# A transformer block on eight cores: which engine issues the first loads, in which order, and when GpSimd zeroes the padding

## The chip, the cores and the metric

One Trainium2 chip. The kernel runs on 8 cores, each with its own batch element of 256 rows, its own copy of the weights in DRAM, and no exchange between cores. The metric is the device time in microseconds of the slowest core, from launch to the last output byte. Cores 0 to 3 are one die, cores 4 to 7 the other.

## The reference

What is computed, cut to its order (`x` is 256 x 256 for each core, `ctx` is 77 x 256, 16 heads of width 16):

```python
x = x + L0_xattn(layernorm(x), ctx, mask0)   # cross attention, self attention, gelu FFN, each with residual and layernorm
x = x + L0_ffn(layernorm(x))                 # fp8-rounded x times fp8-rounded weight
x = x + L1_xattn(layernorm(x), ctx, ctx, mask1)
x = x + L1_ffn(layernorm(x))                 # 8 experts, the best 2 of a softmax router
```

The part around the change is its very beginning:

```python
z = layernorm(x)
q = z @ cq_w + cq_b ;  k = ctx @ ck_w + ck_b ;  v = ctx @ cv_w + cv_b
scores = einsum('bqhd,bkhd->bhqk', q, k) / 4 + mask0
```

## The kernel before, in words

Every engine runs a program of its own, written by hand in the order of one list, SCHEDULE, and they meet only in semaphores. All work is split in two streams (s = 0, 1): two tiles of 128 rows, or two halves of the heads. TensorE writes each product into the next of three PSUM banks of its stream (`ring`), and ScalarE or VectorE reads it out.

SCHEDULE begins with ("ctx",), the layernorm 0 (stats, aggr, rstd, norm), ("z_t", 0) and the phases of attention 0: ("k", 0), ("q", 0), ("ks", 0, 0), ("qs", 0, ..), ("mx", 0, ..). Of these:

- "ctx": TensorE transposes the context (L1100); it waits for the constants, which hold the identity, and for the context. Ahead of it stand 12 products on the constant tile `busy` (L1064, function keep_up), which need no load and only keep TensorE at work. ScalarE copies the result to `ctx_t` (L544) and then rounds the selectors `sel`, `sel_mask` and `sel_max` from the constants (L548 to L553). At the end of this phase ScalarE waits for the columns `col` (the biases).
- stats, aggr (L756 to L764): VectorE, once x has landed in `X`. rstd (L474): GpSimd raises the variance to the power -0.5. Under "rstd" VectorE first casts two selectors from the constants (L770); under "norm" it then writes the normalized `Z` (L780).
- "z_t": TensorE runs 6 more products on `busy` in the first bank and transposes `Z` (L1112); ScalarE (L568) and VectorE (L794) read the two tiles out to `feat`. VectorE then scales `mask_rows` (L798), once the mask has landed.
- "k": TensorE multiplies `ctx_t` by the weights ck, "q": `feat` by cq (both L1074). It waits for each weight by function weights_of. ScalarE rounds the mask (L578) and writes q_hi (L584), VectorE q_lo (L833).
- "ks", "qs" (L1155 to L1167) spread the heads by the selectors; "mx" (L1195) is the first product of scores. "vproj" takes cv.

Loads: SyncE (SP) issues x, constants, context and columns, waits until GpSimd has zeroed `mask_rows`, and then issues the mask, cv (load_weights(2), L425), the rows (1.4 MB, read by all partitions), the further weights, and the small late constants. ScalarE (ACT) issues the weights ck and cq (L533) as its first two instructions, ahead of its table load and its first activation (L536). SP and ACT have a DMA queue each (q1 and q10 in the page).

GpSimd sets the constant tiles at the start (L455 to L465). The padding tile `mpad`, which VectorE fills in part at "negmax" (L873, L877) and TensorE then transposes whole, it zeroes only under the "norm" of layernorm 0 (L496), behind rstd 0 and ahead of its wait for the rows.

Of the kernel before, what the change touches and what calls it, by code (L numbers as in the profile page):

```python
# [10 lines left out]
F32 = mybir.dt.float32  # L11
# [29 lines left out]
STREAMS = (0, 1)  # L41
# [10 lines left out]
W_COLS = {}  # L52
W_GROUPS = []
# [206 lines left out]
def build(nc, x, ctx_in, mask0, mask1, mask1_t, weights, w8_t, cols, rows, router_t, router_b, b_experts,  # L260
          constants, out):
    ex = ExitStack()
    with ex:
# [6 lines left out]
        w = sb("w", [P, W_TOTAL])  # L270
# [8 lines left out]
        col = sb("col", [P, NCOL])  # L279
# [135 lines left out]
        @block.sync  # L415
        def _(eng):
            c = Counter(sems)
            eng.dma_start(X[:, :, :], x.rearrange("(t p) d -> p t d", p=P)).then_inc(x_in, 16)
            eng.dma_start(const[:, :], constants).then_inc(const_in, 16)
            eng.dma_start(ctx_raw[:, :], ctx_in).then_inc(ctx_in_sem, 16)  # L420
            eng.dma_start(col[:, :], cols).then_inc(col_in, 16)

            def load_weights(g):
                a, b, first = W_GROUPS[g]
                eng.dma_start(w[:, a:b], weights[:, first:first + b - a]).then_inc(w_in[g], 16)  # L425

            eng.wait_ge(preset, PRESET_MASK)
            eng.dma_start(mask_rows[MASK_HI_ROW:MASK_LO_ROW + 1:MASK_LO_ROW, 0:NK], mask0.partition_broadcast(2)).then_inc(mask0_in, 16)
            load_weights(2)
            eng.dma_start(row[:, :, :].rearrange("p r d -> p (r d)"), rows.partition_broadcast(P)).then_inc(row_in, 16)  # L430
            for g in range(3, 8):
                load_weights(g)
            for dst, src in ((m8_words[:, :, :], mask1.rearrange("(t p) w -> p t w", p=P)), (m8t_words[:, :], mask1_t),
                             (w8_raw[:, :, :], w8_t.rearrange("(k p) f -> p k f", p=P)),
                             (rb[:, :], router_b.partition_broadcast(P)), (b_ex[:, :], b_experts)):
                eng.dma_start(dst, src).then_inc(late_in, 16)
            for g in range(8, len(W_GROUPS)):
                if g == W_COLS["ex0"][2]:
                    eng.wait_ge(ffn_lo_ready, SPLITS)
                load_weights(g)  # L440
            eng.dma_start(wr[:, :, :], router_t.rearrange("(k p) e -> p k e", p=P)).then_inc(w_in[-1], 16)

            for s in STREAMS:
                if c.unread(s, ("expert", 3)):
                    eng.wait_ge(*c.reader(s, ("expert", 3)))
                eng.dma_start(out[tile(s), :], X[:, s, :]).then_inc(c.counted("stored", s, 16), 16)
            for s in STREAMS:
                if c.news("stored", s, 16):
                    eng.wait_ge(sems["stored"][s], 16)

        @block.gpsimd
        def _(eng):
            g = nc.gpsimd
            c = Counter(sems)
            g.memset(busy[:, :].bitcast(F32), 1.0).then_inc(preset, 1)  # L455
            g.memset(mask_rows[:, :], 0.0).then_inc(preset, 1)
            g.memset(table_in[:, :], 0.0).then_inc(preset, 1)
            g.memset(sel[:, :, :, :].bitcast(F32), 0.0).then_inc(preset, 1)
            g.memset(sel_mask[:, :].bitcast(F32), 0.0).then_inc(preset, 1)
            g.memset(half_neg[:, :], -0.5).then_inc(preset, 1)  # L460
            g.memset(ctx_t[:, :, NK:NKP], 0.0).then_inc(preset, 1)
            for s in STREAMS:
                g.memset(Vx_01[s][:, :, :, HD:HD + 1], 1.0).then_inc(preset, 1)
                g.memset(Vx_2[s][:, :, :, HD:HD + 1], 1.0).then_inc(preset, 1)
            g.memset(bias_qk[:, :, NK:NKP].bitcast(F32), 0.0).then_inc(preset, 1)  # L465
            eng.wait_ge(preset, PRESET_POWER)
            for ph in SCHEDULE:
                n = ph[1] if ph[0] in ("rstd", "norm") else None
                if ph[0] == "rstd":

                    for s in STREAMS:
                        if c.news("var_ready", s, n + 1):
                            eng.wait_ge(sems["var_ready"][s], n + 1)
                    g.tensor_tensor(rstd[:, :], ve[:, :], half_neg[:, :], ALU.pow).then_inc(rstd_ready, 1)  # L474
                if ph[0] == "x_copy":

                    for s in STREAMS:
                        eng.wait_ge(x_rounded, s + 1)
                        g.tensor_tensor(feat_lo[:, :, tile(s)], feat[:, :, tile(s)], feat_hi[:, :, tile(s)].bitcast(F32), ALU.subtract).then_inc(x_split, 1)
                if ph == ("negmax", 2, 0):  # L480

                    for s in STREAMS:
                        if c.news("negmax_ready", s, 5):
                            eng.wait_ge(sems["negmax_ready"][s], 5)
                    for i in range(SPLITS):
                        eng.wait_ge(ex_hi_ready, i + 1)
                        g.tensor_tensor(w_lo[:, split_cols(i)], w[:, split_cols(i, SPLIT_FIRST)], w_hi[:, split_cols(i)].bitcast(F32),  # L487
                                        ALU.subtract).then_inc(ex_lo_ready, 1)
                if ph[0] != "norm":
                    continue  # L490
                for s in STREAMS:
                    if n == 0:
                        if s == 0:

                            for t in STREAMS:
                                g.memset(mpad[t][:, :, :, :].bitcast(F32), 0.0).then_inc(preset, 1)  # L496
                            eng.wait_ge(row_in, 16)

                            g.tensor_tensor(row[:, R_E1, :], row[:, R_E1, :], row[:, R_SOB, :], ALU.add).then_inc(rows_ready, 1)
                            g.tensor_tensor(row[:, R_E2, :], row[:, R_E2, :], row[:, R_FOB, :], ALU.add).then_inc(rows_ready, 1)  # L500

                        if c.news("z_ready", s, Z_COUNT[n]):
                            eng.wait_ge(sems["z_ready"][s], Z_COUNT[n])
                        g.tensor_tensor(R[:, s, :], Z[:, s, :], row[:, R_COB, :], ALU.add).then_inc(c.counted("resid_ready", s), 1)
                        g.tensor_tensor(X[:, s, :], X[:, s, :], row[:, R_E3, :], ALU.add).then_inc(c.counted("x_biased", s), 1)
                    elif n in (1, 2):

                        if n == 1 and s == 0:
                            eng.wait_ge(rows_ready, 2)
                        if c.unread(s, ("oproj", ATT_OF_NORM[n])):  # L510
                            eng.wait_ge(*c.reader(s, ("oproj", ATT_OF_NORM[n])))
                        g.tensor_tensor(R[:, s, :], Z[:, s, :], row[:, R_G1 if n == 1 else R_G2, :], ALU.mult).then_inc(c.counted("pool_step", s), 1)
                        eng.wait_ge(*c.own(s))
                        g.tensor_tensor(R[:, s, :], R[:, s, :], row[:, R_E1 if n == 1 else R_E2, :], ALU.add).then_inc(c.counted("resid_ready", s), 1)
                        if n == 1 and s == 1:

                            for i in range(SPLITS):
                                eng.wait_ge(ffn_hi_ready, i + 1)
                                g.tensor_tensor(w_lo[:, split_cols(i)], w[:, split_cols(i, SPLIT_FIRST)], w_hi[:, split_cols(i)].bitcast(F32),  # L519
                                                ALU.subtract).then_inc(ffn_lo_ready, 1)  # L520
                    elif n in (4, 5):

                        if c.news("z_ready", s, Z_COUNT[n]):
                            eng.wait_ge(sems["z_ready"][s], Z_COUNT[n])
                        g.tensor_tensor(X[:, s, :], X[:, s, :], row[:, R_FFB if n == 4 else R_LOB, :], ALU.add).then_inc(c.counted("x_biased", s), 1)

        @block.scalar
        def _(eng):
            a_ = nc.scalar
            c = Counter(sems)  # L530
            for g in (W_COLS["ck"][2], W_COLS["cq"][2]):
                a, b, first = W_GROUPS[g]
                eng.dma_start(w[:, a:b], weights[:, first:first + b - a]).then_inc(w_in[g], 16)  # L533
            eng.wait_ge(preset, PRESET_TABLE)

            a_.activation(table_out[:, 0:1], table_in[:, 0:1], ACT.Exp)  # L536
            for ph in SCHEDULE:
                name = ph[0]
                if name == "ctx":
# [896 lines left out]
```

## Time and profile before

| | us |
|---|---|
| median of 3 runs (lowest, highest) | 150.69 (150.63, 150.92) |
| the profiled execution's own time | 149.77 |
| its span on the slowest core (all cores) | 147.6 (144.3 to 147.6) |
| PE busy on that core | 132.9 (90%) |
| DVE, ACT, POOL busy | 83.5, 63.2, 43.2 |

The profiled execution is 0.92 us faster than the median, and its span lies 2.2 us under its own time: start and end of the launch are not in the span. PE is the busiest engine in nearly every slice of the span; only in slices 2 and 3 (3.7 to 11 us, of 3.69 us each) does its row show a gap: "7059998...". In the same place the row of the DMA engines stands at 9. All times below are counted from the start of a core's span.

### The profile page before, as it was taken

How to read it: one execution, taken by the hardware profiler on the slowest of the kernel's cores; microseconds unless marked ns; L12 is line 12 of the kernel's file. 1: busy time of each engine (PE TensorE's matmuls, PEld its weight loads, DVE VectorE, ACT ScalarE, POOL GpSimd, SP SyncE). 2: the span in 40 equal slices, each digit the busy share in tenths (PEclk: the TensorE clock that was granted, in tenths of full speed). 3: DMA queues.
4: the chain of work that ended last, by engine and by line, in shares of the span. 5: the costliest groups of instructions: out<-in, count | busy, mean ns of one | idle time of the engine just before them, and what ended most of it. 6: DMA issues, size and time to landing. Idle time of an engine off the chain costs nothing. (4 is left out here: it accounts for less than half of the span.)

```text
span 147.6 us, 2682 instructions; the slowest of 8 cores (144.3 to 147.6 us)
## 1 busy us (share of the span) xinstructions
PE 132.9 (90%) x1013; PEld 108.7 (74%) x1013; DVE 83.5 (57%) x275; ACT 63.2 (43%) x146; POOL 43.2 (29%) x61
## 2 busy tenths in 40 slices
PE   7059998899998988999989998999999899999990
PEld 7059997479877856657979997989786558887770
DVE  2073277253432998733384999636267705569743
ACT  4033445859256326693334621576331582040100
POOL 7040900001799600000170001323204992130000
PEclk9999999999999999999999999689999999999999
DMA  3999999300000078000000000000000000000002
GB/s 74 190 360 305 357 308 302 123 0 7 0 0 0 0 238 333 5 4 0 0 0 4 0 0 0 2 0 4 0 0 2 4 0 0 0 4 0 0 0 71
DMA packets 3888, 9.96 MB, mean 67 GB/s; under 512 B 1231, under 2 KB 2212, under 8 KB 3236
## 3 DMA queue, kind: packets, MB, share of 16 engines
q1 hardware_dynamic: 3588, 9.27, 18.6%
q10 hardware_dynamic: 288, 0.52, 2.0%
q8 instruction: 8, 0.13, 0.4%
q14 instruction: 4, 0.03, 0.1%
HBM read 9.53 MB, written 0.26 MB: 66 GB/s over the span
## 5 line engine op out<-in xcount | busy, mean ns | idle before, releaser
L1064 PE MATMUL ring<-busy 128*128 128x256 f32 x179 | 30.5, 316 | 1.7 <-POOL busy L455 1.1
L1064 PEld LDWEIGHTS ring<-busy 128*128 128x128 f32 x179 | 25.8, 210 | 2.8 <-POOL busy L455 1.1
L474 POOL TENSOR_TENSOR rstd<-ve,half_neg 128x2 f32<-128x2 f32 x7 | 4.9, 700 | 70.5 <-DVE ve L764 70.5
L628 ACT ACTIVATE probs<-ring 77x512 f32<-77x512 f32 (+1 forms) x32 | 16.6, 605 | 7.2 <-PE ring L1234 7.2
L487 POOL TENSOR_TENSOR w_lo<-w,w_hi 128x512 fp32r<-128x512 f32 x8 | 10.0, 1286 | 8.2 <-DVE mpad L877 8.2
L859 DVE TENSOR_REDUCE mxv<-ring 128x2 f32<-128x512 f32 x16 | 9.9, 682 | 3.8 <-PE ring L1198 3.8
L1167 PE MATMUL ring<-q_lo,sel 128*128 128x256 f32 (+1 forms) x48 | 9.3, 290 | 1.2 <-DVE q_lo L833 1.2
L584 ACT ACTIVATE q_hi<-ring,col 128x256 fp32r<-128x256 f32 (+1 forms) x12 | 4.9, 423 | 12.4 <-PE ring L1074 12.3
L833 DVE SCALAR_TENSOR_TENSOR q_lo<-ring,col,q_hi 128x256 fp32r<-128x256 f32 (+1 forms) x12 | 4.8, 418 | 9.1 <-ACT q_hi L584 9.1
L519 POOL TENSOR_TENSOR w_lo<-w,w_hi 128x512 fp32r<-128x512 f32 x8 | 9.9, 1285 | 0.0
L1162 PE MATMUL ring<-q_hi,sel 128*128 128x256 f32 (+1 forms) x48 | 9.3, 292 | 0.2 <-ACT q_hi L584 0.2
L893 DVE RECIPROCAL recip<-ring 128x8 f32<-128x8 f32 x12 | 2.4, 205 | 12.0 <-PE ring L1257 11.9
L1167 PEld LDWEIGHTS ring<-q_lo,sel 128*128 128x128 f32 x48 | 7.0, 189 | 2.1 <-DVE q_lo L833 2.1
L1085 PE MATMUL obank<-probs,Vx 77*17 77x256 f32 (+1 forms) x128 | 8.4, 382 | 0.2 <-ACT probs L628 0.2
L1074 PE MATMUL ring<-feat,w 128*128 128x256 f32 x32 | 8.5, 417 | 0.0
L1032 DVE SCALAR_TENSOR_TENSOR X<-ring,scr,X 128x256 f32<-128x256 f32 x16 | 6.7, 476 | 3.0 <-PE ring L1357 2.8
L856 DVE TENSOR_REDUCE mxv<-ring 128x4 f32<-128x308 f32 x16 | 6.8, 472 | 2.3 <-PE ring L1195 2.2
L1226 PE MATMUL ring<-Qs,Ks 64*77 64x256 f32 (+1 forms) x64 | 7.3, 304 | 0.5 <-ACT probs L628 0.5
L1162 PEld LDWEIGHTS ring<-q_hi,sel 128*128 128x128 f32 x48 | 7.1, 189 | 0.8 <-ACT q_hi L584 0.4
L1074 PEld LDWEIGHTS ring<-feat,w 128*128 128x128 f32 x32 | 6.5, 213 | 1.3 <-issue 0.2
L1226 PEld LDWEIGHTS ring<-Qs,Ks 64*77 64x77 f32 (+1 forms) x64 | 4.3, 164 | 3.7 <-issue 3.5
L1234 PE MATMUL ring<-max_t,sel_max 64*77 64x256 f32 (+1 forms) x64 | 6.6, 280 | 0.3 <-DVE max_t L883 0.3
(185 smaller groups left out, 284.5 us busy)
## 6 DMA issues: line engine op xcount, KB each, us to landing
w<-in_weights SPq DMA_DIRECT2D x4, 1024.0 KB, 11.1
w<-in_weights SPq DMA_DIRECT2D x2, 768.0 KB, 13.3
row<-in_rows SPq DMA_DIRECT2D x1, 1408.0 KB, 10.8
w<-in_weights SPq DMA_DIRECT2D x4, 256.0 KB, 11.9
w<-in_weights ACTq DMA_DIRECT2D x2, 256.0 KB, 7.1
X<-in_x SPq DMA_DIRECT2D x1, 256.0 KB, 6.3
w_raw<-in_w_t SPq DMA_DIRECT2D x1, 256.0 KB
out<-X SPq DMA_DIRECT2D x2, 128.0 KB, 1.8
```

Source lines behind the costliest of these rows:

```text
L487: g.tensor_tensor(w_lo[:, split_cols(i)], w[:, split_cols(i, SPLIT_FIRST)], w_hi[:, split_cols(i)].bitcast(F32), ALU.subtract).then_inc(ex ...
L519: g.tensor_tensor(w_lo[:, split_cols(i)], w[:, split_cols(i, SPLIT_FIRST)], w_hi[:, split_cols(i)].bitcast(F32), ALU.subtract).then_inc(ff ...
L628: a_.activation(probs[s][0:np_, 2 * (gb % 2) + row_half(s, k), :], b[0:np_, :], ACT.Exp, scale=QSCALE).then_inc(c.counted("act_read", s), 1)
L856: ins = v.tensor_reduce(mxv[s][:, :, j, p, :], scores[:, :, :, 0:NK], AX.X, ALU.max)
L859: ins = v.tensor_reduce(mxv[s][:, :, hp // 2, p, hp % 2], b[:, :].rearrange("p (t k) -> p t k", t=TT), AX.X, ALU.max)
L1032: v.scalar_tensor_tensor(X[:, s, :], b[:, h * D:(h + 1) * D], scr[s][:, 7, j:j + 1], X[:, s, :], ALU.mult, ALU.add).then_inc(c.counted("dv ...
L1064: mm(b[:, 0:2 * P], busy[:, 0:P], busy[:, :], start=True, stop=True)
L1074: last = mm(o, left(k), right(k), start=first and k == 0, stop=end and k == n - 1)
L1085: last = mm(obank[j][32 * g:32 * g + HD + 1, s * S:(s + 1) * S], Vx[a][s][0:np_, t, 4 * j + g, :], src, start=t == 0 and s == 0, stop=t == ...
L1162: mm(b[:, j * wide:(j + 1) * wide], sel[:, 2 * key, hp, :], q_hi[s][:, int(key), 0:wide], start=first and j == 0, stop=True, skip_group_ch ...
L1167: last = mm(b[:, j * wide:(j + 1) * wide], sel[:, 2 * key + 1, hp, :], q_lo[s][:, int(key), 0:wide], start=False, stop=True, skip_group_ch ...
L1226: mm(b[0:np_, h * S:(h + 1) * S], Ks[a][s][rows, 2 * j + h, t * P:t * P + np_], Qs[s][rows, 2 * j + h, :], start=a != 2 and h == 0, stop=T ...
```

## The change

SyncE issues x, constants, context, and then the weights ck and cq, which ScalarE issued before. The columns leave SyncE's list; ScalarE issues them after its first activation, behind a wait for x. GpSimd zeroes `mpad` with its other tiles at the start instead of under "norm" of layernorm 0. Counts on the semaphore `preset` stay: 12 for the pads and 14 in all.

```diff
@@ sync
             eng.dma_start(ctx_raw[:, :], ctx_in).then_inc(ctx_in_sem, 16)
-            eng.dma_start(col[:, :], cols).then_inc(col_in, 16)
             def load_weights(g):
...
+            load_weights(W_COLS["ck"][2])
+            load_weights(W_COLS["cq"][2])
             eng.wait_ge(preset, PRESET_MASK)
@@ gpsimd
             g.memset(bias_qk[:, :, NK:NKP].bitcast(F32), 0.0).then_inc(preset, 1)
+            for t in STREAMS:
+                g.memset(mpad[t][:, :, :, :].bitcast(F32), 0.0).then_inc(preset, 1)
             eng.wait_ge(preset, PRESET_POWER)
...
                         if s == 0:
-                            for t in STREAMS:
-                                g.memset(mpad[t][:, :, :, :].bitcast(F32), 0.0).then_inc(preset, 1)
                             eng.wait_ge(row_in, 16)
@@ scalar
-            for g in (W_COLS["ck"][2], W_COLS["cq"][2]):
-                a, b, first = W_GROUPS[g]
-                eng.dma_start(w[:, a:b], weights[:, first:first + b - a]).then_inc(w_in[g], 16)
             eng.wait_ge(preset, PRESET_TABLE)
             a_.activation(table_out[:, 0:1], table_in[:, 0:1], ACT.Exp)
+            eng.wait_ge(x_in, 16)
+            eng.dma_start(col[:, :], cols).then_inc(col_in, 16)
```

## Rows read from the trace of the kernel before

**Rows 1.** Span and mean granted clock of three of the eight cores.

```profile
core 0: 144.7 us, clock 1.000
core 4: 147.6 us, clock 0.998
core 6: 147.6 us, clock 0.988
```

**Rows 2.** L1195 on cores 0, 4, 6: count, ns min/median/max, first and last start us.

```profile
L1195 PE MATMUL ring<-Ks,Qs x64: 279/280/302, 18.5 to 110.5; 64*128 64x78 f32 x64
L1195 PE MATMUL ring<-Ks,Qs x64: 279/280/302, 21.3 to 113.4; 64*128 64x78 f32 x64
L1195 PE MATMUL ring<-Ks,Qs x64: 279/280/302, 20.2 to 113.4; 64*128 64x78 f32 x64
```

**Rows 3.** Timeline of core 6, PE: start us, us, instructions [idle before, releaser].

```profile
9.16 0.49 PE L1100 MATMUL ring<-const,ctx_raw 77*128 77x77 f32 x2 [5.13 <-DMA ctx_raw<-in_ctx]
...
10.81 1.06 PE L1112 MATMUL ring<-const,Z 128*128 128x128 f32 x4
11.66 1.83 PE L1074 MATMUL ring<-ctx_t,w 128*128 128x78 f32 x8
13.29 2.82 PE L1074 MATMUL ring<-feat,w 128*128 128x256 f32 x8
```

**Rows 4.** Timeline of core 6, DVE and POOL, 7 to 11 us.

```profile
7.05 0.75 DVE L756 BATCH_NORM_STATS2 stats<-X 128x6 f32<-128x256 f32 x2 [5.10 <-DMA X<-in_x]
8.39 0.70 POOL L474 TENSOR_TENSOR rstd<-ve,half_neg 128x2 f32<-128x2 f32 x1 [5.03 <-DVE ve L764]
8.96 1.33 DVE L770 CAST sel<-const 128x256 fp32r<-128x256 f32 x2 [0.75 <-DMA const<-in_constants]
9.03 0.99 POOL L496 MEMSET mpad<- 128x512 f32 x2
10.22 0.73 DVE L780 TENSOR_SCALAR Z<-X,mv,rstd 128x256 f32<-128x256 f32 x2
```

**Rows 5.** Issues of core 6: KB each, median us from issue to landing.

```profile
w<-in_weights ACTq DMA_DIRECT2D x2, 256.0 KB, 7.1
X<-in_x SPq DMA_DIRECT2D x1, 256.0 KB, 6.3
out<-X SPq DMA_DIRECT2D x2, 128.0 KB, 1.8
col<-in_cols SPq DMA_DIRECT2D x1, 17.5 KB, 7.3
```

**Rows 6.** Core 6 by stretch: engines busy, granted clock, DMA share, GB/s at the end.

```profile
0.00:4.30 4.30, 2.93 (x12) 2.64 (x12) 0.97 (x2) 1.49 (x2) 2.83 (x16) 1.00 0.50 104
0.00:7.10 7.10, 2.93 (x12) 2.64 (x12) 1.02 (x3) 1.49 (x2) 2.83 (x16) 1.00 0.64 127
0.00:9.00 9.00, 2.93 (x12) 2.64 (x12) 2.17 (x11) 1.49 (x2) 3.44 (x17) 1.00 0.72 171
...
28.00:32.00 4.00, 3.85 (x47) 2.16 (x40) 1.44 (x8) 2.58 (x7) 0.00 (x0) 1.00 0.01 3
```

**Rows 7.** Timeline of core 0: the same steps of PE and DVE.

```profile
8.81 0.49 PE L1100 MATMUL ring<-const,ctx_raw 77*128 77x77 f32 x2 [4.79 <-DMA ctx_raw<-in_ctx]
...
12.52 1.93 PE L1074 MATMUL ring<-feat,w 128*128 128x256 f32 x8
8.51 0.43 DVE L770 CAST sel<-const 128x256 fp32r<-128x256 f32 x2 [0.37 <-DMA const<-in_constants]
...
9.05 1.35 DVE L780 TENSOR_SCALAR Z<-X,mv,rstd 128x256 f32<-128x256 f32 x2
```

**Rows 8.** Timeline of core 7: x and context.

```profile
4.95 0.75 DVE L756 BATCH_NORM_STATS2 stats<-X 128x6 f32<-128x256 f32 x2 [3.00 <-DMA X<-in_x]
8.24 0.49 PE L1100 MATMUL ring<-const,ctx_raw 77*128 77x77 f32 x2 [4.20 <-DMA ctx_raw<-in_ctx]
```

**Rows 9.** Timeline of core 6: ScalarE's first work behind its wait for the columns.

```profile
11.54 0.38 ACT L568 ACTIVATE feat<-ring 128x256 f32<-128x256 f32 x1 [0.72 <-PE ring L1112]
```

## The prediction, made before the changed kernel was run

> **What bounds the kernel now.** I read the cores' spans first, then on each core the start of L1195, the first product of scores, then the timeline up to there. The spans [rows 1] differ by 2.9 us between cores 0 and 6; L1195 starts at 18.5 on core 0, 21.3 on core 4 and 20.2 on core 6 [rows 2]. Taking one from the other, core 0 needs 126.2 us from there to its end, core 4 126.3, core 6 127.4 (core 6 has the lower clock of the three, 0.988 against 1.000 and 0.998 [rows 1]). So a core's rest is 126.2 to 127.4 whatever its start was, and a start that comes earlier is carried to the end nearly whole. That is the lever of this change: it touches only the first 21 us.
>
> What sets L1195? On core 6 TensorE stands idle for 5.13 us until the context has landed at 9.16, does two transposes and six products on `busy`, and transposes Z at 10.81, 1.65 us later; products for k start at 11.66 and for q at 13.29, with no gap between [rows 3]. Core 0 has the same with the context at 8.81 [rows 7]. The other branch to the transposes is x: landed at 7.05, rstd done at 9.09 (8.39 and 0.70), Z written from 10.22, first half ready at about 10.6 [rows 4], just in time for 10.81. So two branches arrive almost together: the context plus 1.65, and x through VectorE. The path is the arrival of x, constants and context; a gain in one branch alone would be lost in the other.
>
> **Why they arrive late.** On core 6 x is 256 KB, issued first, and landed 6.3 us after its issue; the two weights that ScalarE issued beside it took 7.1 in the median [rows 5]. By 7.1 us the core's DMA engines had moved 127 x 7.1 = 900 KB [rows 6]. That is x and the two weights (768) and some more. So x came when both queues' first loads were through, not after its own 256 KB. The context stands behind x (256) and constants (69) and is 77 KB: 402 KB. It was usable at 9.16, when 171 x 9 = 1540 KB had been moved [rows 6], of which 512 were ck and cq and the rest loads behind it on SP's queue: the slowest DMA engines lag the mean. All loads up to the context in both queues are 914 KB, so they were 914 / 1540 = 0.59 of what was moved.
>
> **Part 1: ck and cq behind the context on SP's queue.** This removes 512 KB ahead of or beside x, constants and context. My estimate: the landed share stays 0.59, so the context (402 KB) is there when 402 / 0.59 = 680 KB have been moved. The core moved 104 x 4.3 = 447 KB by 4.3 us and 900 by 7.1 [rows 6], so between them 680 lie at 4.3 + 2.8 x (680 - 447) / (900 - 447) = 5.7. Small packets go first now (x in 1 KB rows, constants in 0.5 KB rows, where the weights had 2 KB rows), so I add 0.3: context at 6.0, 3.15 earlier than 9.16. Bounds: if the context lags by as many KB as before, 1540 - 914 = 626, it is there at 402 + 626 = 1028 KB, by the rate between 7.1 and 9 us ((1540 - 900) / 1.9 = 337) at 7.5, 1.7 earlier; if it lags by nothing, at 402 / 104 = 3.9, but then x bounds. For x: 256 / 0.59 = 434 KB, which is 4.2, and with the same 0.3 4.5. The lower bound is the output's store, 128 KB in 1.8 us from issue with nothing beside it [rows 5], so 0.74 + 1.8 and as much again for the second half, under 4.3; the upper one is core 7, where x landed at 4.95 with the weights beside it [rows 8].
>
> Then VectorE and GpSimd: from x to the end of rstd 9.09 - 7.05 = 2.04, so 6.55, and Z's first half 0.5 later, 7.05. TensorE: 6.0 + 1.65 = 7.65 for the transposes of Z, against 10.81: -3.15. The context's branch is late now, by 0.6. The constants are read by VectorE's casts ahead of Z: 325 / 0.59 = 550 KB, at 5.0 and with the addition 5.3, before the variance is done (rstd starts 1.34 after x [rows 4], so at 5.8), so the casts, which take 0.43 on core 0 [rows 7], are through before rstd's end at 6.55.
>
> What is late next is the weights, since each load moved behind others: ck is complete with 658 KB, by the same share at 1115 KB, that is 7.1 + 215 / 337 = 7.7; cq with 914 KB at 1550, 9.0. Their readers come at 7.65 + 0.85 = 8.5 and 8.5 + 1.63 = 10.1 (steps of [rows 3]). Cover of 0.8 and 1.1 us, so nothing is charged; if it is gone, the excess is the cost one for one. SP has two issues more and one less ahead of the mask, cv and the rows. The mask is 0.6 KB behind cq, so there at 9.0 to 9.3; its reader on VectorE (L798) stands right behind the read of Z, about 9.1: 0 to 0.2 late, beside TensorE's q products, which hide it for 2.8 us (L1155 behind them is the first to need it). cv is read behind L1195 only. The later weights are the same bytes in the same queue, all in by 28 us, where the DMA share is 0.01 [rows 6]; and core 0, which reaches L1195 2.8 us before core 4, has no longer rest [rows 1, 2], so they bound neither. I charge nothing.
>
> **Part 2: the columns.** ScalarE's table load stood behind its two issues and now comes sooner, with nobody waiting for it. Then it waits for x, at 4.5, and issues the columns, 0.45. Behind this wait in ScalarE's queue stand the copy of ctx_t and the selectors, which can't start before the context at 6.0, so the wait itself costs nothing; TensorE's k waits for ctx_t, but only behind Z's transposes. The columns land between 1.8 (the store) and 7.3 us (the columns before, behind three loads) after an issue at 4.6 [rows 5]: 6.4 to 11.9. I take 3.5, nearer the store, since nothing stands ahead of them in q10: 8.1. ScalarE reads Z out behind its wait for them, at 11.54 before [rows 9], wanted at 8.4 after; q needs that at 10.1, and it takes 0.38. So columns up to about 9.6 are free.
>
> **Part 3: the padding.** On core 6 the memset pair (9.03 to 10.02) lies over the casts, which take 1.33 instead of core 0's 0.43; on core 0 it lies over Z, which takes 1.35 instead of core 6's 0.73 [rows 4, 7]. So it costs VectorE 0.6 to 0.9 us. It now runs behind the other tiles: GpSimd's busy time stands at 2.83 both by 4.3 and by 7.1 us, VectorE's at 0.97 and 1.02 [rows 6], so the 1.0 us end by 5.3 at the latest, and rstd is wanted at 5.8: cost nothing. In the kernel before this cost was mostly covered by the six products on `busy`; after, it would have made Z's branch 7.7 to 7.9, equal to TensorE's. So alone it is worth 0 to 0.3, and it keeps the gain of part 1.
>
> **Sum.** Core 6: L1195 from 20.2 to 17.05, span 147.6 - 3.15 = 144.45. Core 4 gains as much or 0.3 more, since there TensorE waited for Z. The profiled execution would be 149.77 - 3.15 = 146.6, and the median 150.69 - 3.15, which is **147.5 us**.
>
> **The rivals.**
> - The context keeps its lag in KB, or the queue with x alone isn't faster than two: context at 7.5 or, as on core 7, where x landed 2 us earlier than on core 6 and the context still came only at 8.24 [rows 8], later. Gain 0.9 to 1.7: 149.0 to 149.8, say 149.3. For it: core 7. Against it: there the 512 KB lay beside it. In sentences of their own: the Trainium skill (DMA: Bandwidth & Descriptors, Issuing engines are not separate DMA queues) states that DMAs of several engines interleave on the same 16 DMA engines and that issuing on more engines saves only the time to issue. Read for the issue alone this would make the move worth nothing or one issue's loss; that the load of the other queue is interleaved with x is what the two landings of [rows 5] agree with. 15%.
> - The clock. On core 0 the eight q products take 1.93 us, on core 6 2.82 [rows 3, 7], at the same recorded clock of 1.00 [rows 6], so core 6 reached 2.4 GHz later, from 1.2, and core 4 later still: from the context to L1195 core 0 takes 9.7, core 6 11.0. Where it rises is drawn anew on each core. If a core with a late context now draws 1.3 more and the 127.4, span 145.7, median 148.8. 12%.
> - Less lag: context and x both 1 us earlier than I take; Z bounds. 146.4. 8%.
> - **Slower: the columns come late.** One mechanism at one place: ScalarE's read of Z stands behind col_in. If the columns take as long as before, 7.3 after their issue at 4.6, they land at 11.9; q then starts at 12.3 or more, and k's q_hi too; against 13.29 before this is still a gain. To be slower they must land past 13 us, 8.4 from issue. That would be if their completion waited for the mask, cv (256 KB) and the rows (1408 KB) on the other queue too: 914 + 1664 = 2578 KB, moved at 9 + (2578 - 1540) / 337 = 12.1, with the lag of 626 KB at 13.9. Then ScalarE's read ends at 14.3, q starts 1.0 later than before: 151.7. Against it: the columns went through in 7.3 with all of 914 KB at their side [rows 5]. The Trainium skill (DMA: Bandwidth & Descriptors, Queues, rings and completion order) states that a completion lands only after every earlier write of that DMA engine, across its queues; which of the rows' writes are earlier than the columns' is what it leaves to the traffic, and by it the 13.9 would be possible. 6%.
> - The change doesn't do what it says: the arrival is set by something other than the order (the start of all cores' loads at once), the context comes at 9 as before: 150.7. 4%.
>
> **How the numbers follow.** Forecast 55%, rivals as given. Faster by over 0.2% (0.3 us, about what a measurement of this kernel can tell from no change): 55 + 15 + 12 + 8 = 90%, of which I leave 2 to the unknown: 0.88. Within: 0.05. Slower: 0.07. The range takes in the late context's middle and the clock above, and less lag below: 146.2 to 149.4.
>
> **What would show it.** Context's transposes (L1100) at 5.5 to 6.5 on the late cores, x's stats at 4.2 to 4.8, Z's transposes 1.65 after L1100, casts 0.43 and Z 0.73 on all cores, L1195 at 16 to 18.5, no idle time ahead of the k and q products for a weight, and none of ScalarE's ahead of L568 beyond TensorE's. From L1195 to the end 126.2 to 127.4 as before. It is wrong if L1100 comes after 7.5, if L568 has a DMA as releaser and q starts late, or if the rest after L1195 grows.

## The result and the profile after

The change makes the kernel slower: 159.28 us median of 4 runs (157.51 to 159.77) against 150.81 (150.63 to 151.79) of the kernel before beside it. The ratio is 1.053, 95% interval 1.043 to 1.062. The forecast was 147.5. The execution profiled took 157.51 us. Medians below are over all executions of a kernel, while ratios (below 1 is faster than the kernel before) leave out the slow ones, in which one die was over 1% longer at a lower clock or the time over 1.5% above the kernel's fastest; where the loss is the clock itself, a ratio therefore shows a kernel at its best.

The spans of the changed kernel by core, answering to [rows 1]:

```profile
core 0: 155.4 us, clock 0.988
core 1: 148.4 us, clock 0.964
core 2: 143.1 us, clock 0.999
core 3: 153.2 us, clock 0.941
core 4: 154.4 us, clock 0.941
core 5: 144.5 us, clock 0.988
core 6: 148.8 us, clock 0.963
core 7: 143.7 us, clock 0.987
```

Before, all eight lay between 144.3 and 147.6. Now cores 2, 5 and 7 are at 143.1, 144.5 and 143.7, about the 3.15 us below their 146.2, 146.8 and 146.5 that was forecast for core 6, and five are later than the slowest was. The metric takes the slowest, so three fast cores count for nothing.

The start of core 0, PE's timeline, answering to [rows 3, 7] (start us, us, instructions, [idle before, releaser]):

```profile
5.88 0.49 PE L1100 MATMUL ring<-const,ctx_raw 77*128 77x77 f32 x2 [1.85 <-DMA ctx_raw<-in_ctx]
...
7.53 1.05 PE L1112 MATMUL ring<-const,Z 128*128 128x128 f32 x4
8.37 1.88 PE L1074 MATMUL ring<-ctx_t,w 128*128 128x78 f32 x8
...
12.79 3.75 PE L1074 MATMUL ring<-feat,w 128*128 128x256 f32 x8 [2.54 <-issue]
...
24.03 1.93 PE L1195 MATMUL ring<-Ks,Qs 64*128 64x78 f32 x16
```

Up to k everything is 2.9 us earlier than [rows 7] have it. Then TensorE stands for 2.54 us, q begins at 12.79 (before 12.52), takes 3.75 us instead of 1.93, and L1195 comes at 24.0 instead of 18.5 [rows 2]. What q waits for is in the timelines of VectorE and ScalarE on the same core, answering to [rows 4, 7, 9]:

```profile
3.73 0.75 DVE L756 BATCH_NORM_STATS2 stats<-X 128x6 f32<-128x256 f32 x2 [1.78 <-DMA X<-in_x]
...
5.85 0.74 DVE L780 TENSOR_SCALAR Z<-X,mv,rstd 128x256 f32<-128x256 f32 x2 [0.59 <-POOL rstd L477]
...
12.31 0.38 ACT L568 ACTIVATE feat<-ring 128x256 f32<-128x256 f32 x1 [4.77 <-DMA col<-in_cols]
```

ScalarE stands 4.77 us for the columns. The issues of core 0 tell why, answering to [rows 5]:

```profile
row<-in_rows SPq DMA_DIRECT2D x1, 1408.0 KB, 11.4
X<-in_x SPq DMA_DIRECT2D x1, 256.0 KB, 3.0
...
col<-in_cols ACTq DMA_DIRECT2D x1, 17.5 KB, 8.6
```

x takes 3.0 us where it took 6.2 on this core, but the columns, 17.5 KB alone in their queue, take 8.6 (5.7 to 10.1 over the eight cores). On core 2, where they took 6.4, q and L1195 read:

```profile
10.77 1.97 PE L1074 MATMUL ring<-feat,w 128*128 128x256 f32 x8 [0.66 <-issue]
...
16.79 1.08 PE L1195 MATMUL ring<-Ks,Qs 64*128 64x78 f32 x16
```

**Core 0's 10.7 us, added up** (155.4 against 144.7): q starts 0.3 later; from q to L1195 it takes 11.2 instead of 6.0, so 5.2; from L1195 to the transposes of the output (L1257) 13.7 instead of 9.8, so 3.9; a short dip of the clock at 100 to 104 us costs 1.1 (the rest after L1195 of the kernel before is 127.4 with such a dip and 126.3 without); 0.2 is left over. More than four fifths of it, 9.1 us, is neither load nor wait: TensorE runs at half clock, 1.2 instead of 2.4 GHz. The pair of products of `q_hi` by `sel` (L1162) takes 0.63 us on core 0 and 0.40 on core 6, at the same place in the work. The clock column of core 0 says 1.00 there, so the durations have to tell; number 4 has a core with the same durations whose clock column says 0.50.

```profile
21.98 0.63 PE L1162 MATMUL ring<-q_hi,sel 128*128 128x256 f32 x2
```

```profile
20.81 0.40 PE L1162 MATMUL ring<-q_hi,sel 128*128 128x256 f32 x2
```

**Cores 3 and 4** reach L1195 at 20.0 and 21.3, practically where they did before (19.9 and 21.3), and lose 6 to 7 us elsewhere. Core 3 by stretches (busy time of PE, PEld, DVE, ACT, POOL; granted clock; DMA share; GB/s):

```profile
104.00:108.00 4.00, 3.92 (x25) 3.10 (x25) 1.83 (x4) 2.15 (x4) 0.00 (x0) 1.00 0.00 0
108.00:112.00 4.00, 3.72 (x34) 3.10 (x34) 3.34 (x11) 0.54 (x2) 0.66 (x1) 0.89 0.01 2
112.00:116.00 4.00, 4.00 (x22) 2.35 (x20) 2.62 (x5) 0.73 (x3) 4.00 (x4) 0.50 0.02 4
...
128.00:132.00 4.00, 4.00 (x24) 3.49 (x23) 1.66 (x6) 0.48 (x1) 0.00 (x0) 0.98 0.00 0
```

So there are three things to explain: why the columns are late, why TensorE is still at half clock so long behind a short pause ahead of q, which costs up to 9 us, and what takes the clock at 111 us, far from any changed line.

### The profile page after: what moved, and what is told of

It reads as the page before. It is cut to its first block and busy times, and to the rows that moved or that the text cites. A ratio compares the mean times of both kernels' runs of the same rounds, so it can differ in the third digit from the quotient of the medians.

```text
span 155.4 us, 2682 instructions; the slowest of 8 cores (143.1 to 155.4 us)
## 1 busy us (share of the span) xinstructions
PE 142.3 (92%) x1013; PEld 117.1 (75%) x1013; DVE 82.9 (53%) x275; ACT 63.2 (41%) x146; POOL 43.2 (28%) x61
## 5 line engine op out<-in xcount | busy, mean ns | idle before, releaser
L1167 PE MATMUL ring<-q_lo,sel 128*128 128x256 f32 (+1 forms) x48 | 11.5, 345 | 1.3 <-DVE q_lo L833 1.2
L1074 PE MATMUL ring<-feat,w 128*128 128x256 f32 x32 | 9.4, 452 | 2.6 <-issue 2.5
L1162 PE MATMUL ring<-q_hi,sel 128*128 128x256 f32 (+1 forms) x48 | 11.2, 337 | 0.2 <-ACT q_hi L584 0.2
L1167 PEld LDWEIGHTS ring<-q_lo,sel 128*128 128x128 f32 x48 | 9.2, 248 | 2.2 <-DVE q_lo L833 2.2
L584 ACT ACTIVATE q_hi<-ring,col 128x256 fp32r<-128x256 f32 (+1 forms) x12 | 4.8, 424 | 12.9 <-PE ring L1074 12.7
L1162 PEld LDWEIGHTS ring<-q_hi,sel 128*128 128x128 f32 x48 | 9.1, 238 | 0.9 <-ACT q_hi L584 0.4
L893 DVE RECIPROCAL recip<-ring 128x8 f32<-128x8 f32 x12 | 2.4, 206 | 12.3 <-PE ring L1257 12.1
L1226 PE MATMUL ring<-Qs,Ks 64*77 64x256 f32 (+1 forms) x64 | 8.3, 339 | 0.5 <-ACT probs L628 0.5
L1226 PEld LDWEIGHTS ring<-Qs,Ks 64*77 64x77 f32 (+1 forms) x64 | 5.0, 188 | 3.9 <-issue 3.3
L1234 PE MATMUL ring<-max_t,sel_max 64*77 64x256 f32 (+1 forms) x64 | 7.4, 311 | 0.0
```

Of the source, the lines that this page charges most:

```text
L1074: last = mm(o, left(k), right(k), start=first and k == 0, stop=end and k == n - 1)
L1162: mm(b[:, j * wide:(j + 1) * wide], sel[:, 2 * key, hp, :], q_hi[s][:, int(key), 0:wide], start=first and j == 0, stop=True, skip_group_ch ...
L1167: last = mm(b[:, j * wide:(j + 1) * wide], sel[:, 2 * key + 1, hp, :], q_lo[s][:, int(key), 0:wide], start=False, stop=True, skip_group_ch ...
L1226: mm(b[0:np_, h * S:(h + 1) * S], Ks[a][s][rows, 2 * j + h, t * P:t * P + np_], Qs[s][rows, 2 * j + h, :], start=a != 2 and h == 0, stop=T ...
```

## The experiments

"q to L1195" is the stretch from the first q product to the first product of scores; at full clock it takes 6.0 us.

**1. The changed kernel again.** No edit.

> The changed kernel once more, on one chip with the three below. Both theories: 157 to 160 us, with the columns landing 5.5 to 10 us after their issue, L568 as the last thing ahead of the q products, and several cores over 152 us. A third one, that the 8.5 us were a matter of the chip it ran on: within 1 us of the kernel before, 151.

156.71 us (154.65 to 157.95), ratio 1.021 (1.011 to 1.031). Spans 143.5 to 148.6, and one core, 7, at 155.8. Columns 6.2 to 9.4 us after issue; q to L1195 10.3 on cores 2 and 4, 11.2 on core 7, which alone also takes 13.1 from L1195 to L1257 instead of 9.8. The slowdown is there again, though less than the 157 to 160 expected; the profile has one core over 152 us, not several, and which core pays is not the same one.

**2. The columns back on SyncE, behind the context.**

```diff
@@ sync
             eng.dma_start(ctx_raw[:, :], ctx_in).then_inc(ctx_in_sem, 16)
+            eng.dma_start(col[:, :], cols).then_inc(col_in, 16)
@@ scalar
-            eng.wait_ge(x_in, 16)
-            eng.dma_start(col[:, :], cols).then_inc(col_in, 16)
```

> The columns back on SyncE behind the context; all else as changed. Theory A (the late columns are the whole loss, by the stall of the q products and by what TensorE's clock does after its pause): columns down by 6.5, L568 waits for TensorE only, q products at 9.5 to 10.5 on all cores, no core over 147, time 146.5 to 148. Theory B (the loss comes from somewhere else, from the early start or the weights behind the context, and the columns cost their 1 us): 155 to 158, with cores at a low clock as in the changed kernel.

153.49 us (147.98 to 155.26), no ratio. The time expected by theory A, 146.5 to 148, was missed. The columns land 3.3 to 4.6 us after issue, no core waits for them at L568, q starts at 9.1 to 11.8. The best two of ten executions (147.98 and 148.04) come within 0.6 us of what was forecast for the change; the others have a core or two at 149 to 153. In the profile, core 2 goes from q to L1195 in 11.3 us although TensorE waited only 0.34 us ahead of q, for cq, and core 0 loses the clock at 107 us. So late columns are not the only way to either loss.

**3. The columns first on ScalarE, without the wait for x.**

```diff
+            eng.dma_start(col[:, :], cols).then_inc(col_in, 16)
             eng.wait_ge(preset, PRESET_TABLE)
             a_.activation(table_out[:, 0:1], table_in[:, 0:1], ACT.Exp)
-            eng.wait_ge(x_in, 16)
-            eng.dma_start(col[:, :], cols).then_inc(col_in, 16)
```

> The columns on ScalarE's queue as its first instruction at 0.7 us, with no wait for x; all else as changed. Theory A: they land before the bulk of the loads moves, by 4 to 6 us, and the time is that of the run before it or 0.3 less, 146 to 148. If a transfer of 0.1 KB rows on the second queue is slow whatever stands on the first: 8.5 us from issue, landing at 9 to 10, q up to 1 us late: 147.5 to 149. Theory B: 155 to 158.

149.34 us (147.97 to 154.81), ratio 0.979 (0.971 to 0.987): faster than the kernel before, if above the 146 to 148 expected, and two of six executions took 153.67 and 154.81. Core 0's row of the columns:

```profile
col<-in_cols ACTq DMA_DIRECT2D x1, 17.5 KB, 2.4
```

1.8 to 2.8 us on all cores, from the same queue. What makes them late is when they are issued, not who issues them. Now ck is last on some cores; core 1:

```profile
10.15 2.00 PE L1072 MATMUL ring<-ctx_t,w 128*128 128x78 f32 x8 [2.38 <-DMA w<-in_weights]
```

**4. The kernel before, with the columns alone moved behind x on ScalarE.**

> The kernel before with one edit: the columns go to ScalarE, behind the wait for x (so behind its two weights in its own queue too). x lands at 5 to 7.7 as before, the issue is at 5 to 8. Theory A: the columns land 6 to 9 us later, at 12 to 16, q products at 13 to 17 on most cores against 11.9 to 13.5, with a pause of TensorE ahead: 154 to 160. Theory B: the columns alone cost what the stall is, 1 to 3 us, 151.5 to 154.

160.11 us (159.54 to 161.11), ratio 1.054 (1.045 to 1.063). This one edit makes the whole slowdown. Core 2:

```profile
15.49 3.75 PE L1076 MATMUL ring<-feat,w 128*128 128x256 f32 x8 [1.12 <-issue]
...
26.73 1.93 PE L1197 MATMUL ring<-Ks,Qs 64*128 64x78 f32 x16
```

```profile
8.00:12.00 4.00, 1.96 (x10) 1.99 (x11) 1.48 (x4) 1.27 (x6) 1.63 (x3) 0.50 0.88 348
...
32.00:36.00 4.00, 4.00 (x33) 3.26 (x34) 2.02 (x9) 2.18 (x5) 0.00 (x0) 0.61 0.02 6
```

Its columns took 8.2 us (8.2 to 11.2 over the cores) and its pause is 1.12 us. By its stretches (the second fence) the granted clock is 0.50 from 8 to 32 us and 0.61 in the stretch behind. It had fallen while TensorE waited for the context, well ahead of the pause at 14.4 to 15.5; what goes with the pause is that it doesn't come back before the scores. Its span is 157.4, when the seven others are at 148.8 to 150.9.

**5. The changed kernel with the pause ahead of q filled** with 14 products on `busy`.

```diff
-    ('ctx',): (12, 0), ('z_t', 0): (6, 0), ...
+    ('ctx',): (12, 0), ('q', 0): (14, 0), ('z_t', 0): (6, 0), ...
```

> The changed kernel with 14 more products on busy between TensorE's k and q products, where it waits for the columns. They last 3.3 us at the half clock, 1.7 at the full one. Theory A (two losses: the wait for the columns, and a clock that rises late because TensorE paused ahead of q): the columns land as late as before (5.5 to 10 us after issue) and q starts no sooner, but no core takes over 8.5 us from q to L1195, the fastest 6; time 151 to 153. Theory C (the clock has nothing to do with the pause): still cores with 10 to 11 us from q to L1195, time 156 to 159. A loss of the clock at 107 to 112 us (6.7 us) may remain under both.

153.12 us (152.83 to 153.22), ratio 1.019 (1.004 to 1.033). Core 4, and core 5, where the columns took 11.3 us and the filling doesn't reach:

```profile
9.76 1.91 PE L1064 MATMUL ring<-busy 128*128 128x256 f32 x14
11.51 1.89 PE L1074 MATMUL ring<-feat,w 128*128 128x256 f32 x8
```

```profile
9.10 2.83 PE L1064 MATMUL ring<-busy 128*128 128x256 f32 x14
16.27 3.75 PE L1074 MATMUL ring<-feat,w 128*128 128x256 f32 x8 [4.34 <-issue]
```

q to L1195 is 5.9 to 6.7 on seven cores, 8.5 on core 5, which is the slowest (151.1). The filling computes nothing and does not bring the columns sooner; it takes away the half clock behind the pause. What is left is the columns.

**6. The padding alone** (the kernel before, with only the memsets moved).

> The kernel before with one edit, the padding zeroed among GpSimd's first tiles. As my prediction has it: casts 0.43 and Z 0.73 us on all cores, the transposes of Z unmoved but on a core like core 4 (0.3 earlier), time within 0.3 of the kernel before. If the padding is part of the loss: over 1 us slower.

152.06 us (151.68 to 154.5) against 152.71 beside it, ratio 1.011 (0.985 to 1.038): no difference that this can tell, neither for nor against the 0 to 0.3 us forecast.

**7. The changed kernel, with cv, the rows and the later loads held back until the columns are in.**

```diff
             eng.dma_start(mask_rows[...], mask0.partition_broadcast(2)).then_inc(mask0_in, 16)
+            eng.wait_ge(col_in, 16)
             load_weights(2)
```

> The changed kernel, but SyncE issues cv, the rows and all behind them only once the columns have landed. Theory D (the columns wait behind the traffic of the other queue): with only ck and cq (512 KB) at their side they land 2.5 to 4.5 us after their issue instead of 5.7 to 10.1. Theory E (issue behind x, or their rows of 0.1 KB on this queue, are slow by themselves): 5.5 us or more still. Time 150 to 156, since cv and all later weights come some 4 us later.

148.22 us (148.13 to 148.31, 2 runs), ratio 0.986 (0.960 to 1.011), as the kernel before scattered on this chip (149.45 to 157.5); number 11 repeats it. Core 0's columns, and core 3's q:

```profile
col<-in_cols ACTq DMA_DIRECT2D x1, 17.5 KB, 3.9
```

```profile
10.46 2.74 PE L1075 MATMUL ring<-feat,w 128*128 128x256 f32 x8
```

Columns 3.9 to 4.4 us on all cores, issued where the change issues them, behind x: close to the 3.5 of the forecast. No pause ahead of q above 0.29 us, q at 8.3 to 10.5, L1195 at 14.3 to 17.3. So the bulk queued on SyncE beside them is what delays the columns in the change. The time is better than the 150 to 156 expected.

Its price: L1195 to L1257 takes 10.4 to 12.4 us instead of 9.8. TensorE waits for no weight there. The rows land later, so GpSimd's additions to them now run beside VectorE's two small steps on `mpad`, and TensorE waits for the second one. Core 0:

```profile
19.84 0.72 POOL L505 TENSOR_TENSOR R<-Z,row 128x256 f32<-128x256 f32 x1
19.95 0.74 DVE L878 SCALAR_TENSOR_TENSOR mpad<-mxv,mpad 128x8 fp32r<-128x8 f32 x2
20.75 0.63 PE L1209 MATMUL ring<-const,mpad 128*128 128x128 f32 x4 [1.34 <-DVE mpad L878]
```

On core 0 of the kernel before, the same step takes 0.30 at 23.5 us and TensorE waits 0.34 for it. The 12.4 is core 4's, which waits 1.20 there and then has a granted clock of 0.50 from 24 to 28 us.

**8. Number 3 with 20 products on `busy` ahead of the context instead of 12.**

> The columns first on ScalarE's queue (as in the third run), and 20 instead of 12 products on busy ahead of the context's transposes, so that TensorE has work from 1.1 to about 5.5 us, when the context lands. Theory A: on most cores the clock is at its full rate before the k and q products, q to L1195 takes 6.0 to 6.3 us, first L1195 at 14 to 16, fastest cores' spans 141 to 142, time 146 to 148. If 8 more only delay: as the third run or 1 us slower. A loss of the clock at 107 to 112 us (6.7 us) may remain, which gives 153 to 154 in those executions.

153.22 us (152.15 to 156.36), ratio 1.017 (0.999 to 1.034). Expectation missed. q to L1195 is 6.0 to 6.1 on three cores, 7.5 to 7.7 on four, and on core 4 11.3 (span 154.2):

```profile
1.10 4.64 PE L1062 MATMUL ring<-busy 128*128 128x256 f32 x20 [1.10 <-POOL busy L456]
...
8.38 1.12 PE L1072 MATMUL ring<-ctx_t,w 128*128 128x78 f32 x8 [0.59 <-DMA w<-in_weights]
11.60 3.78 PE L1072 MATMUL ring<-feat,w 128*128 128x256 f32 x8 [2.10 <-DMA w<-in_weights]
```

The twenty ran, and products for k ran at full clock (1.12 us for the eight, against 1.88 on core 0 above). The wait of 2.10 us for cq then gave it back: q at half clock. More work ahead didn't protect; work in the gap did (number 5).

**9. Number 3 with the rows alone held back, until cq is in.**

> The columns first on ScalarE's queue (third run) and the rows of 1.4 MB issued by SyncE only once cq has landed. Theory D (bulk of the queue delays what lands beside it): cq, which behind and beside the rows came at 9 to 12, lands 1 to 2 us sooner, q starts at 8.5 to 10 on all cores, L1195 at 14.5 to 17.5, time 146.5 to 148.5, below the run with the rows behind the columns by up to 1 us. If only the columns were delayed by the rows: 147.5 to 149.5.

149.25 us (147.36 to 152.0), ratio 0.983 (0.972 to 0.993). No better than number 3, and above the 146.5 to 148.5 expected: ck and cq are no longer waited for but for 0.32 us on core 2 (q 9.1 to 10.5), but L1195 to L1257 is 9.8 to 12.7. The cause is number 7's: TensorE waits up to 1.1 us for VectorE's two steps on `mpad` beside GpSimd's additions, and on cores 2, 3 and 4 (12.4 to 12.7) the clock falls to half there.

**10. A pause with no load moved.** The kernel before, with eight activations ahead of L568 on ScalarE.

```diff
+                        if n == 0:
+                            for i in range(8):
+                                a_.activation(gelu[i % 2][:, i // 2, :], busy[:, :].bitcast(F32), ACT.Copy)
```

> The kernel before with one addition: 8 activations of 128x256 (0.4 us each, into tiles that nobody reads) ahead of ScalarE's read of Z (L568), so 3.2 us in which nothing of the loads changes and TensorE pauses ahead of q, after k's products have hidden 1.2. Theory A (a pause ahead of q costs its own length and loses TensorE's clock besides): q at 14 to 15.5, on some cores 8 to 11 us from q to L1195, time 154 to 160. Theory F (the clock was lost by the traffic or the early start, not by the pause): q to L1195 6 to 7.8 us as before, time 1.5 to 2.5 above the kernel before.

158.32 us median of 5 (155.56 to 161.06), too scattered for a ratio. The pause is 1.0 to 1.5 us, on core 5 1.4:

```profile
14.08 2.56 ACT L570 ACTIVATE gelu<-busy 128x256 f32<-128x256 f32 x8 [0.72 <-PE ring L1115]
...
17.00 1.97 PE L1077 MATMUL ring<-feat,w 128*128 128x256 f32 x8 [1.37 <-issue]
```

This profile has no core with a slow start (q to L1195 6.0 to 7.9), but cores 5 and 7 lose the clock at 114 us and end at 156. A pause of 1.0 to 1.5 us made the kernel 7 us slower without any DMA being touched.

**11. Number 7 again**, beside 9, 10 and 12.

> The changed kernel with cv and the rows behind the columns' landing once more, with an interval: 148 to 149, faster than the kernel before by 1.5 to 2 per cent. If the two executions of the first time were luck with the clock: 150 to 154.

148.97 us (146.84 to 156.61), ratio 0.968 (0.958 to 0.978): with numbers 3 and 9, a version that beats both kernels. The columns take 3.6 to 4.7 us. In the profile core 4 lost the clock at 106.7 and is the slowest, 148.5.

**12. Number 10 with the 14 products ahead of q.**

> The run with 8 activations, and 14 products on busy between k and q. Theory A: the pause is filled, q starts as late, but no core takes over 8 us from q to L1195; time 1 to 2.5 above the kernel before, 2 or more below the run without the 14. Theory F: as the run without them, or later by up to 1 us.

156.63 us (151.89 to 158.43), no ratio; the 1 to 2.5 us above the kernel before (151.31) that were expected came in one execution of four. q to L1195 is 5.9 to 6.0 on all eight cores: the slow start is gone. Core 7 lost the clock at 112.7 all the same (154.7, the others 145.6 to 148.7). So the late loss is a second thing, and filling ahead of q doesn't answer it.

**13 and 14. Where the late loss sits.** In every core of the profiles up to here that has it, eight in all, the clock falls at one place: at the first transpose of the maxima of attention 2 (L1208), behind 24 small products of scores. Number 13 is number 10 once more; number 14 adds eight products on `busy` there:

```diff
-    ('ks', 2, 0): (1, 0), ...
+    ('ks', 2, 0): (1, 0), ('mx', 2, 0): (1, 1), ('mx', 2, 1): (1, 1), ('mx', 2, 2): (1, 1), ('mt', 2, 0): (2, 0), ...
```

> The kernel before with eight extra activations of 128x256 on ScalarE ahead of its read of Z (a pause of TensorE ahead of q with no load moved), once more, as the base for the next kernel. Both theories: 155 to 159 us, one or two cores of each execution at 153 to 157 us, and where such a core is profiled its clock falls to half for 17 us at the first transpose of the maxima of attention 2 (behind 24 small products of scores), at 107 to 115 us.

> The same, plus one product on busy per stream ahead of each of the score phases 0, 1, 2 of attention 2, and two ahead of the first transpose of its maxima: eight products of 0.13 us, at most 1.0 us on the path. Theory (the late loss is set off by what TensorE does in those 3.5 us, the small score products): no core falls to half clock there, the slowest core is back at 148 to 151 us, the time 151 to 153. Rival (it is drawn by what lies before, the start or the whole load, and only shows there): one or two cores of each execution still lose it, at that place or a few us later, and the time is 156 to 160.

Number 13: 159.25 us (157.27 to 160.9, 7 runs), ratio 1.050 (1.045 to 1.055). Number 14: 153.09 (152.5 to 159.71, 5 runs), ratio 1.012 (1.008 to 1.015). Core 7 in 13, then in 14:

```profile
111.28 0.64 PE L1198 MATMUL ring<-Ks,Qs 64*128 64x78 f32 x8
112.20 0.76 PE L1211 MATMUL ring<-const,mpad 128*128 128x128 f32 x4 [0.28 <-DVE mpad L880]
...
113.41 1.07 PE L1198 MATMUL ring<-Ks,Qs 64*128 64x78 f32 x8
```

```profile
113.76 0.50 PE L1067 MATMUL ring<-busy 128*128 128x256 f32 x2
114.10 0.60 PE L1211 MATMUL ring<-const,mpad 128*128 128x128 f32 x4
...
114.92 0.64 PE L1198 MATMUL ring<-Ks,Qs 64*128 64x78 f32 x8
```

Eight products of scores go from 0.64 to 1.07 us in 13 and stay at 0.64 in 14. Three more cores, in 13, lost the clock there (154.1, 155.1, 154.4), none of 14. So what TensorE does in that stretch, small products and then a gap of 0.28, has a part in it, and eight products that compute nothing and cost 1.0 us save some 6 (the filling thins out the small products and closes the gap, and no run separates the two). That 14 is still above the kernel before is the pause itself, the 1.0 us, and in the profile two cores with a slow start (11.2 on both).

The stretch alone does not do it, though. The kernel before has the same products and the same gap on all eight cores of its profile and keeps its clock there. Core 4 in the kernel before, then in the changed one:

```profile
112.17 0.63 PE L1208 MATMUL ring<-const,mpad 128*128 128x128 f32 x4 [0.28 <-DVE mpad L877]
```

```profile
112.11 0.91 PE L1208 MATMUL ring<-const,mpad 128*128 128x128 f32 x4 [0.28 <-DVE mpad L877]
```

Same core, same gap, 0.06 us apart in time: one loses the clock, the other doesn't. Nor is a late core new: 5 of the 42 executions of the kernel before beside these runs have a core over 152 us, against all 8 of the changed kernel and all 12 of numbers 10 and 13. The change and the pause make a rare event common; by which way they do, no run shows.

**15. The changed kernel with both fillings**, ahead of q and in attention 2.

> The changed kernel with 14 products on busy ahead of q and the eight in attention 2. If both losses of the clock are answered by filling, cores at 144 to 149.5 us in every execution, time 149 to 152: 1.0 us dearer by the eight products, and the pause for the columns stays. If the fill of attention 2 does nothing, single cores still stand at 151 to 155.

151.30 us (150.36 to 159.99, 11 runs) against 151.4, ratio 1.000 (0.996 to 1.005). No core of the profile above 148.8, but five of the eleven executions have a core at 150.0 to 157.8, where 144 to 149.5 was expected in every one. The fillings give back the change's loss in most executions, but not its gain, since the columns are still late (L568 at 8.6 to 12.5).

**16. Number 7 with the filling in attention 2.**

> The changed kernel with the rows' loads held back until the columns have landed, and the eight products in attention 2. Theory: cores at 143 to 147 us in all executions, none at 148.5 or more, time 148 to 149.5 with hardly any scatter (without the eight it was 148.2 and 149.0, with single executions to 156.6). Rival: the scatter stays, and the time is 1 us more than without the eight.

152.6 us (147.3 to 156.71, 5 runs), ratio 0.980 (0.974 to 0.985): the rival's side, the scatter stays. The columns take 4.3 to 5.0 us. In the profile cores 2, 3 and 7 lost the clock again, at 116 to 118 us and for 10 us, behind another gap. Core 3, PE, DVE and POOL:

```profile
113.84 0.41 PE L1209 MATMUL ring<-const,mpad 128*128 128x128 f32 x2 [1.41 <-DVE mpad L878]
115.06 0.41 PE L1209 MATMUL ring<-const,mpad 128*128 128x128 f32 x2 [0.81 <-DVE mpad L878]
```

```profile
110.75 1.73 DVE L874 TENSOR_SCALAR mpad<-mxv 128x8 fp32r<-128x8 f32 x2
112.39 2.53 DVE L878 SCALAR_TENSOR_TENSOR mpad<-mxv,mpad 128x8 fp32r<-128x8 f32 x2
```

```profile
108.69 9.90 POOL L491 TENSOR_TENSOR w_lo<-w,w_hi 128x512 fp32r<-128x512 f32 x8 [8.60 <-DVE mpad L878]
```

VectorE's two small steps take 2.53 us beside GpSimd's splitting of the weights; the same two took 0.30 at 107.9, ahead of it. On core 0 of the same run they fell otherwise between GpSimd's pieces, took 1.30, TensorE waited 0.19 and kept its clock. The Trainium skill (GPSIMD Engine Reference, Key points) states that GpSimd shares its SBUF interfaces with VectorE and contends with instructions that have two SBUF inputs; L878 has two, and the trace agrees with 2.53 against 0.30.

## Why the prediction was wrong, point by point

- **Part 1 came true, with a little more.** x at 3.55 to 4.26 (forecast 4.5), context at 5.4 to 6.4 (6.0), transposes of Z at 6.8 to 7.9 (7.65), 1.65 behind the context where TensorE bounds. The estimate by landed share held, though its two working numbers (0.59, and 0.3 for small rows) were never tested one by one, so that they came out together may be luck. The issuing rule that was weighed as a rival did not decide: on core 6 x landed in 3.3 instead of 6.3 us once 512 KB beside it were gone.
- **"Nothing is charged" for ck was nearly right.** k waited for ck on three of eight cores, 0.5, 0.6 and 1.5 us; on all of them the columns were later still.
- **The first step that failed is in Part 2, "I take 3.5"** for the columns from issue to landing. They took 5.7 to 10.1 us. The range taken from the rows, 1.8 to 7.3, was too short: its upper end had 914 KB beside it, and now cv and the rows, 1664 KB, were issued at the same time. That nothing stood ahead of them in q10 looked at their queue and not at the traffic they share the engines with. The runs show it from both sides: 1.8 to 2.8 issued before the bulk (number 3), 3.6 to 5.0 with the bulk held back (numbers 7, 11 and 16).
- **The rival "slower: the columns come late" had the place, and the price of the wait alone.** It asked for a landing past 13 us and gave 151.7. On cores 1, 4 and 6 they did land past 13 (ScalarE reads Z at 13.7, 13.3 and 14.2). Cores 1 and 6, which keep their clock later on, end at 148.4 and 148.8, so 0.8 and 1.2 us above the slowest core before (147.6), and the rival had 1.0. The slowest core is another matter. Core 0's columns landed at 12.3, q started 0.3 later than before, and the core lost 10.7 us. Nor do columns wait for all the rows: on core 0 the rows were in at 15.6, 3.3 us after the columns. How much of the delay is bandwidth and how much the order in which completions are told stays open; no run separates them.
- **The second failed step, and the larger one, is unspoken in it: a pause costs its own length.** The clock was a rival only for a late start of the kernel, priced at 1.3 us. Where TensorE paused ahead of q, single cores stayed at half clock and took 11.2 and 13.7 us for two stretches that take 6.0 and 9.8, and others later fell to half clock for 17 us. The rest after L1195, which was put at 126.2 to 127.4, held on cores 1, 2, 5, 6 and 7 (126.3 to 127.4) and was 131.4, 133.2 and 133.1 on cores 0, 3 and 4.
- **The padding** did what was said (cast 0.43, Z 0.74, the memset behind the other tiles at 3.29), and alone can't be told from nothing.

What stays open: why the same pause costs one core 9 us and its neighbour nothing, and why a pause at 12 us makes the loss at 111 us so much more frequent. Where the clock rises differs from core to core and execution to execution, and these runs only show which gaps it falls in. That the late loss in the changed kernel itself is answered by the filling in attention 2 rests on 13 against 14 and on 15, where both fillings are in; the filling in attention 2 was not tried alone on it.

## What to carry to other kernels

A small load that something waits for goes ahead of the bulk of all queues, whatever engine issues it; its landing is not to be estimated from what stands in its own queue, but from all that is issued before it lands. A wait that is put ahead of a product is to be priced by the clock it may cost on the worst of all cores, not by its own length; if it can't be avoided, fill it with products on a constant tile and look whether the slowest core moves. And when a filling or a shift moves work, look again for two engines that now run side by side.

## What the hardware showed that was not expected

- 17.5 KB took 1.8 to 3.3 us issued first (numbers 3, 8 and 9), 3.6 to 5.0 with x, constants, context and two weights about (7, 11 and 16), and 5.1 to 11.3 with 1664 KB on the other queue besides (the changed kernel, 1, 5 and 15).
- Pauses of TensorE of 0.3 to 3.9 us ahead of q went, on one to three cores of six profiles, with half clock into the scores (10.3 to 11.3 us from q to L1195 instead of 6.0): on core 2 of number 4 it was 0.50 from 8 to 32 us. On the other cores pauses as long left that stretch at 6.0 to 8.5 us, where the kernel before has 6.0 to 7.8. The pair of products that takes 0.40 us takes 0.63 then.
- With PE busy 3.92 and 3.72 of 4.00 us the clock fell at 107 to 114 us for 17 us, behind a stretch of small products and a gap of 0.28 us. With eight 0.13 us products in that stretch no core of the profiles fell there (159.25 against 153.09 in numbers 13 and 14), but in number 16 three fell a few us later, and in the kernel before the same gap took nothing on eight cores.
- Two 128x8 steps of VectorE grew from 0.30 to 0.74 us beside GpSimd's additions of 128x256 and to 2.53 beside its steps of 128x512. Holding a load back moved the first into the way, and cost 0.6 to 1.2 us.
